# x1 and h2 reloaded and summed by GpSimd during the layers; each group's output turned, added and stored as its chunks end

## The chip, the cores and the metric

The kernel runs on one core of one Trainium2 chip. The metric is the device time of one execution in microseconds (us). Engines: TensorE (PE; its weight loads PEld), VectorE (DVE), ScalarE (ACT), GpSimd (POOL) and SyncE (SP), which here only issues DMAs and waits for them.

## What is computed

A graph network on 3125 nodes of 128 features, with 53125 edges (src, dst, weight). The first block takes the layer norm and ReLU of x, a weighted maximum over incoming edges and a small MLP, and gives x1. The second takes h2, the ReLU of the layer norm of x1, through four rounds of a gated cell, and returns x1 + h2 + the last state:

```python
    x = x + _L0_gnn_ref(h, edge_index, edge_weight, L0_gnn_w1, ...)      # x is x1 from here on
    h = jnp.maximum(_layernorm(x, axis=-1), 0.0)                         # h2
    # _L1_gnn_ref(h, ...):
        x = node_embed                                                   # h2
        for l in range(NUM_LAYERS):                                      # 4
            m = x @ weight[l]
            agg = jax.ops.segment_sum(m[src], dst, num_segments=n_nodes)
            x = _gru_cell(agg, x, w_ih, w_hh, b_ih, b_hh)
        return x + node_embed
    x = x + _L1_gnn_ref(h, ...)
```

## The kernel before

**Tiling.** The 3125 nodes are 25 tiles of 128 (the last has 53 rows), the tiles 7 groups (six of 4 tiles, the last of one). The state is kept as columns, features on partitions, in `xT` (128 x 3200); in the layers it is worked in 7 chunks of 448 columns. Group g covers columns 512 g to 512 g + 511, so it is final when the cell has passed chunk `chunk_of(g)` - 1: chunks 1, 2, 3, 4, 5, 6 and 6 for groups 0 to 6.

**Stages.** `edges` walks the edges and makes `counts`, a matrix of small counts (how many edges go from each node to each node, one byte each), up to about 560 us. `mlp` makes x1 and h2 group by group and stores both to DRAM (`x1_dram`, `h2_dram`); its tiles are `xr` (x1, three group slots), `h2` (three slots), `u_in` and `act1` (two slots each). `layers` then runs from about 614 us on. The tiles of `mlp` stay allocated while `layers` runs, those of `edges` don't.

**A layer.** For each chunk c TensorE multiplies the state's rows (in two parts, `parts`) with the counts of 25 tiles (`agg_pe`, line 1743, 49 matmuls). ScalarE and VectorE widen the byte counts of the next chunk into a ring of five slots (`widen_act`, line 1717, `widen_dve`, line 1723), each slot free again when TensorE has used it. One chunk later TensorE runs six products of the gate (`gate_pe`, lines 1760 to 1765), and ScalarE and VectorE the cell (lines 1780 to 1783 and 1789 to 1799), whose last step, line 1799, writes `xT` and posts `x_new`. TensorE may start gate c only when VectorE has read gate c-1 out of PSUM (`hn_i`, line 1792). Between layers the state is turned back into rows (`m_group_pe`, line 1659).

**The output.** Each engine works through its own list in program order. In the last layer TensorE turns groups 0 and 1 between gates 5 and 6 and the others behind gate 6 (`output_pe`, line 2030), into two PSUM banks by turns. SyncE waits until the last sum has been made, and then loads all of h2 and x1 from DRAM (lines 2013 and 2014) into `rx` and `r1`, which lie in the space of `counts`. VectorE adds each group's transposes to h2 (`output_dve`, line 2040); x1 is added by GpSimd for groups 0 to 4 and by VectorE for 5 and 6 (line 2050), and SyncE stores group after group (line 2020). Before that SyncE's list in the layers is one load of folded weights per layer (`folds_sp`, line 2005), each behind the layer before it.

Of the kernel before, what the change touches and what calls it, by code (L numbers as in the profile page):

```python
# [6 lines left out]
P = 128  # L7
# [55 lines left out]
def gnn_kernel(nc, x, src, dst, edge_weight, w1, b1, w2, b2, eps, weight, w_ih, w_hh, b_ih, b_hh, out):  # L63
# [9 lines left out]
    with ExitStack() as ctx:  # L73
# [29 lines left out]
        with ExitStack() as inner:  # L103
            second, rows_stored, h2, folds = mlp(nc, pl, w, sems, xT, weight, x, h1_dram, run_dram, x1_dram, h2_dram, fold_dram,
                                          shared, banks, inner, "", edge_sems)
            with ExitStack() as innermost:
                first = edges(nc, pl, w, counts, x, src, dst, edge_weight, w1, b1, w2, b2, eps, weight, w_ih, w_hh,
                              b_ih, b_hh, h1_dram, run_dram, banks, innermost, edge_sems, folds)
            with ExitStack() as innermost:
                third, start = layers(nc, pl, w, sems, counts, xT, parts, high, fold_dram, x1_dram, h2_dram, out,  # L110
                                      rows_stored, shared, banks, innermost, "", None, edge_sems, h2)
            run_together(nc, first, second, start, third)
# [900 lines left out]
def mlp(nc, pl, w, sems, xT, weight, x, h1_dram, run_dram, x1_dram, h2_dram, fold_dram, shared, banks, ctx, tag="",  # L1013
# [350 lines left out]
    def mlp_act(act, start=None):  # L1364
# [19 lines left out]
    rows_stored = [(rows_out[g % 3], 2 * total(g, 3)) for g in range(G - 3, G)]  # L1384
    return Stage([ahead_sp, mlp_sp], mlp_pool, mlp_act, mlp_pe, mlp_dve), rows_stored, h2, Folds(
        fold_turned_pe, fold_turned_act, folded_pe, folded_act, folded)
# [203 lines left out]
def layers(nc, pl, w, sems, counts, xT, parts, high, fold_dram, x1_dram, h2_dram, out, rows_stored, shared, banks, ctx, tag="",  # L1590
           one_by_one=None, edge_sems=None, h2=None):

# [5 lines left out]
    def sem(name):  # L1598
        return kept_semaphore(nc, sems, name)

    wide = sb("wide", [P, RING, FIVE, W], F32R)
    fold_now = w["fold_now"]
# [248 lines left out]
    def layer_pe(pe, l, begun, more, output):  # L1851
# [4 lines left out]
        for c in range(1, S):  # L1856
            agg_pe(pe, l, c)
            if c < S - 1:
                gate_pe(pe, l, c - 1)
        if more:  # L1860
            m_groups_pe(pe, l + 1, range(0, 2))
        gate_pe(pe, l, S - 2)
        if more:
            m_groups_pe(pe, l + 1, range(2, early - 1))
        else:
            output(pe, range(0, 2))
        gate_pe(pe, l, S - 1)
        if more:
            m_groups_pe(pe, l + 1, range(early - 1, early))
        else:  # L1870
            output(pe, range(2, G))

    def layer_other(engine, l, begun, more, widen, sums, cell, messages, output):
# [6 lines left out]
        for c in range(1, S):  # L1880
# [6 lines left out]
            if c < S - 1:  # L1887
                cell(engine, l, c - 1)
        if more:
            messages(engine, l + 1, range(0, 2))  # L1890
# [3 lines left out]
        elif output:  # L1894
            output(engine, range(0, 2))
        cell(engine, l, S - 1)
        if more:
            messages(engine, l + 1, range(early - 1, early))
        elif output:
            output(engine, range(2, G))  # L1900

    def layers_pe(pe):
        layer_pe(pe, 0, True, True, None)
        with pe.Fori(1, pl.L - 1) as l:
            layer_pe(pe, l, False, True, None)
        layer_pe(pe, pl.L - 1, False, False, output_pe)

# [92 lines left out]

    def folds_sp(sp):
        for l in range(pl.L):
            if l:
# [3 lines left out]
    def output_sp(sp):  # L2007
        if not one_by_one:
            sp.wait_ge(wide_used, RING + five_of(pl.L, 0, 0))
        for s, n in rows_stored:  # L2010
# [42 lines left out]
    def output_pool(pool):  # L2053
        pool.wait_ge(x1_in, 32)
        for g in range(pooled):
            pool.wait_ge(with_h2, g + 1)
            add_x1(nc.gpsimd, g).then_inc(summed, 1)

    def layers_sp(sp):
        folds_sp(sp)  # L2060
        output_sp(sp)

# [6 lines left out]
    def layers_dve(dve):  # L2069
# [3 lines left out]
        else:  # L2073
            layers_other(dve, widen_dve, None, gate_dve, m_groups_dve, output_dve)

    start = Start(pe_ahead, first_pe, first_dve, act_ahead, dve_ahead, first_act)
    return Stage([layers_sp] if one_by_one else [twins_sp, layers_sp], output_pool, layers_act,
                 general_pe if one_by_one else layers_pe, layers_dve), start


# [22 lines left out]
```

## Time and profile before

| | us |
|---|---|
| median of 3 runs | 1046.32 (1045.83 to 1046.74) |
| the profiled execution | 1045.52 |
| its span | 1043.5 |
| TensorE, VectorE, ScalarE, GpSimd busy | 697.2, 673.2, 657.8, 441.9 |
| period of a chunk in the layers | 14.32 |
| last compute instruction ends | 1032.43 |

The span runs from the first to the last instruction of the profiled execution; its own time is 2.0 us more. TensorE's granted clock is given as a share of its full 2.4 GHz: 0.50 is 1.2 GHz. In timelines xN joins N instructions of one group; what stands in brackets is the idle time ahead of them and who ended it. Idle time of an engine that is not the last to be ready costs nothing. Matmul records overlap, so a pair of 0.91 us may take 0.75 of the chain.

### The profile page before, as it was taken

How to read it: one execution, taken by the hardware profiler on the slowest of the kernel's cores; microseconds unless marked ns; L12 is line 12 of the kernel's file. 1: busy time of each engine (PE TensorE's matmuls, PEld its weight loads, DVE VectorE, ACT ScalarE, POOL GpSimd, SP SyncE). 2: the span in 40 equal slices, each digit the busy share in tenths (PEclk: the TensorE clock that was granted, in tenths of full speed). 3: DMA queues.
4: the chain of work that ended last, by engine and by line, in shares of the span. 5: the costliest groups of instructions: out<-in, count | busy, mean ns of one | idle time of the engine just before them, and what ended most of it. 6: DMA issues, size and time to landing. Idle time of an engine off the chain costs nothing. (4 is left out here: it accounts for less than half of the span.)

```text
span 1043.5 us, 13185 instructions
## 1 busy us (share of the span) xinstructions
PE 697.2 (67%) x2549; PEld 424.8 (41%) x2549; DVE 673.2 (65%) x1837; ACT 657.8 (63%) x1486; POOL 441.9 (42%) x464
## 2 busy tenths in 40 slices
PE   1254445444454444554455899999999999999992
PEld 1011111111111111111112678778877887788771
DVE  8787777777778777787777854446444644464424
ACT  5876666666666666766663786556556655665630
POOL 2777777777777777777777500000000000000002
PEclk9975555555655565665555999999999999999996
DMA  6533333333333333333334520000000000000024
GB/s 184 152 108 105 103 101 103 101 103 109 104 104 101 103 101 103 103 101 103 106 108 125 165 57 1 1 0 9 1 1 0 8 0 0 0 9 1 0 63 123
DMA packets 58997, 74.87 MB, mean 72 GB/s; under 512 B 11425, under 2 KB 36735, under 8 KB 58962
## 3 DMA queue, kind: packets, MB, share of 16 engines
q1 hardware_dynamic: 44722, 45.27, 13.5%
q0 software_dynamic: 14240, 29.19, 10.9%
q8 instruction: 15, 0.25, 0.1%
q14 instruction: 20, 0.16, 0.1%
HBM read 39.67 MB, written 34.58 MB: 71 GB/s over the span
## 5 line engine op out<-in xcount | busy, mean ns | idle before, releaser
L450 POOL DMA_INDIRECT rows<-h_rows,idx x416 | 400.3, 962 | 146.5 <-issue 122.5
L638 PE MATMUL bank<-hot_cnt,hot_src 128*128 128x500 bf16 x416 | 201.7, 586 | 290.0 <-DVE hot_cnt L881 271.3
L1743 PE MATMUL bank<-wide,parts 128*128 128x448 f32 x1372 | 288.3, 368 | 0.9 <-ACT parts L1693 0.5
L1743 PEld LDWEIGHTS bank<-wide,parts 128*128 128x128 f32 x1372 | 256.2, 188 | 25.8 <-issue 7.4
L894 DVE SCALAR_TENSOR_TENSOR xs_run<-xs_run,now,rows 128x128 f32<-128x128 f32 x415 | 141.2, 340 | 112.4 <-ACT rows L577 112.1
L638 PEld LDWEIGHTS bank<-hot_cnt,hot_src 128*128 128x128 bf16 x416 | 27.1, 109 | 454.3 <-DVE hot_cnt L881 206.3
L1717 ACT CAST wide<-counts 128x1344 fp32r<-128x1344 uint8 x140 | 182.3, 1313 | 44.5 <-PE bank L1743 40.5
L2050 POOL TENSOR_TENSOR counts<-counts 128x512 f32<-128x512 f32 x5 | 6.6, 1359 | 432.8 <-DMA counts<-x_rows 432.8
L881 DVE TENSOR_SCALAR hot_cnt<-iota_count,now 128x500 bf16<-128x500 f16 x416 | 144.9, 369 | 0.0
L904 DVE TENSOR_TENSOR counts<-bank,counts 128x500 f32 x208 | 140.2, 674 | 6.5 <-PE bank L638 0.2
L577 ACT ACTIVATE rows<-rows,w_now 128x128 f32<-128x128 f32 x416 | 132.4, 388 | 6.5 <-DMA rows<-h_rows,idx 6.5
L1723 DVE CAST wide<-counts 128x896 fp32r<-128x896 uint8 x140 | 85.0, 624 | 79.2 <-PE bank L1743 79.1
L560 ACT ACTIVATE hot_src<-iota_src,src_now 128x128 bf16<-128x128 bf16 x416 | 131.6, 387 | 3.0
L574 ACT COPY idx<-src_walk 128x4 int32 (+1 forms) x100 | 19.2, 192 | 143.4 <-DMA rows<-h_rows,idx 143.2
L1789 DVE SCALAR_TENSOR_TENSOR shared<-bank,bhhc,shared 128x448 f32<-128x448 f32 x28 | 19.1, 684 | 113.3 <-ACT shared L1780 113.3
L564 ACT ACTIVATE hot_src<-hot_src,ones_col 128x512 bf16<-128x512 bf16 x104 | 75.0, 722 | 3.4
L1780 ACT ACTIVATE shared<-bank,bsum 128x448 f32<-128x448 f32 x28 | 17.7, 633 | 69.8 <-PE bank L1765 69.8
L647 PE MATMUL bank<-dst_walk,at_part 128*128 128x209 f32 x100 | 40.0, 555 | 0.0
L647 PEld LDWEIGHTS bank<-dst_walk,at_part 128*128 128x128 f32 x100 | 33.6, 336 | 9.3 <-issue 6.7
L1783 ACT ACTIVATE shared<-shared,bihc 128x448 f32<-128x448 f32 x28 | 18.7, 670 | 24.8 <-DVE shared L1792 24.8
L1795 DVE TENSOR_TENSOR shared<-xT,shared 128x448 f32<-128x448 f32 x28 | 17.5, 625 | 20.6 <-ACT shared L1783 20.6
L1760 PE MATMUL bank<-shared,fold_now 128*128 128x448 f32 x56 | 25.9, 543 | 5.4 <-DVE shared L1792 5.4
(197 smaller groups left out, 657.4 us busy)
## 6 DMA issues: line engine op xcount, KB each, us to landing
run_rows<-xs_run SPq DMA_DIRECT2D x104, 256.0 KB, 2.1
rows<-h_rows,idx POOLq DMA_INDIRECT x416, 2.5
xs_run<-in_x_dram SPq DMA_DIRECT2D x6, 256.0 KB, 4.3
h_rows<-xs_run SPq DMA_DIRECT2D x6, 256.0 KB
shared<-h_rows SPq DMA_DIRECT2D x6, 256.0 KB, 4.5
xr<-in_x_dram SPq DMA_DIRECT2D x6, 256.0 KB, 4.2
x_rows<-xr SPq DMA_DIRECT2D x6, 256.0 KB, 3.1
h_rows<-h SPq DMA_DIRECT2D x6, 256.0 KB, 2.3
```

Of the source, the lines that this page charges most:

```text
L450: pool.indirect_dma_start(out=rows[:, b, j, :], out_offset=None, in_=h1_dram, in_offset=bass.IndirectOffsetOnAxis(ap=idx[:, b, j:j + 1], a ...
L560: ins = nc.scalar.activation(hot_src[:, u % 2, j, :], iota_src[:, :], ACT.Abs, bias=src_now[:, 4 * (u % DEPTH) + j:4 * (u % DEPTH) + j + 1])
L564: nc.scalar.activation(hot_src[:, u % 2, :, :], hot_src[:, u % 2, :, :], ACT.Relu, bias=ones_col[:, 0:1], scale=-1.0).then_inc(src_ready, 1)
L577: ins = nc.scalar.activation(rows[:, b, j, :], rows[:, b, j, :], ACT.Copy, scale=w_now[:, 4 * b + j:4 * b + j + 1])
L638: mm = nc.tensor.matmul(countP[v][:, 0:TW], hot_src[:, u % 2, 2 * v + j, :], hot_cnt[:, 2 * v + j, :], start=(j == 0), stop=(j == 1))
L647: mm = nc.tensor.matmul(nodeP[:, 0:HALF + 1], at_part[:, h, :], dst_walk[:, h, :], start=(h == 0), stop=(h == 1))
L881: ins = nc.vector.tensor_scalar(hot_cnt[:, j, :], iota_count[:, :], now[:, 1, k:k + 1], None, ALU.is_equal)
L894: nc.vector.scalar_tensor_tensor(out=runs_b[:, u, j, :], in0=runs_b[:, pu, pj, :], scalar=now[:, 2, 4 * u + j:4 * u + j + 1], in1=rows[:, ...
L904: nc.vector.tensor_tensor(win, countP[v][:, 0:TW].rearrange("p (t d) -> p t d", d=WIN), win, ALU.add).then_inc(cnt_added, 1)
L1717: nc.scalar.copy(wide[:, slot_of(c, j), 0:3, :], counts[:, FIVE * j:FIVE * j + 3, c * W:(c + 1) * W]).then_inc(act_wide, 1)
L1723: nc.vector.tensor_copy(wide[:, slot_of(c, j), 3:FIVE, :], counts[:, FIVE * j + 3:FIVE * j + FIVE, c * W:(c + 1) * W]).then_inc(dve_wide, 1)
L1743: mm = nc.tensor.matmul(aP[c % 2][:, 0:W], parts[:, t, k, :], wide[:, slot_of(c, j), t % FIVE, :], start=(t == 0 and k == 0), stop=(t == T ...
```

## The change

`mlp` hands over its tiles `h2`, `xr`, `u_in` and `act1`. In layer 0, once the first gate has been made, SyncE loads x1 and h2 group by group (`rows_again_sp`): x1 into the place that will hold the sum (the slots of `xr` for groups 0 to 2, those of `h2` for 3 to 5, a part of `u_in` for 6), h2 into two staging slots (`act1`). GpSimd adds the staging slot to the sum slot (`rows_sum_pool`). A load waits for the sum two groups before it. Only then SyncE goes on to the weights of layer 1. In the last layer TensorE turns group c-3 behind the sums of chunk c and gate c-1, for c from 3 to 6 (group 3 comes ahead of gate 5), and groups 4 to 6 behind gate 6 (`rows_out_pe`); a group from 2 on waits until VectorE has emptied its bank. VectorE makes one addition per group (`rows_out_dve`), behind cells 2 to 5 for groups 0 to 3, behind cell 6 for the others, and SyncE stores each group as it is posted (`rows_out_sp`). The loads at the end, the additions of x1 and their waits are gone. The variant `one_by_one`, which these inputs don't take, keeps the old way.

```diff
--- before.py
+++ after.py
@@ -101,14 +101,14 @@
         high = sb("high", [P, 2, 4, P], F32)
         shared = sb("shared", [P, 2, 12 * P], F32)
         with ExitStack() as inner:
-            second, rows_stored, h2, folds = mlp(nc, pl, w, sems, xT, weight, x, h1_dram, run_dram, x1_dram, h2_dram, fold_dram,
+            second, rows_stored, kept, folds = mlp(nc, pl, w, sems, xT, weight, x, h1_dram, run_dram, x1_dram, h2_dram, fold_dram,
                                           shared, banks, inner, "", edge_sems)
             with ExitStack() as innermost:
                 first = edges(nc, pl, w, counts, x, src, dst, edge_weight, w1, b1, w2, b2, eps, weight, w_ih, w_hh,
                               b_ih, b_hh, h1_dram, run_dram, banks, innermost, edge_sems, folds)
             with ExitStack() as innermost:
                 third, start = layers(nc, pl, w, sems, counts, xT, parts, high, fold_dram, x1_dram, h2_dram, out,
-                                      rows_stored, shared, banks, innermost, "", None, edge_sems, h2)
+                                      rows_stored, shared, banks, innermost, "", None, edge_sems, kept)
             run_together(nc, first, second, start, third)
 
 
@@ -1382,7 +1382,7 @@
                 s4_act(act, turn - 2)
 
     rows_stored = [(rows_out[g % 3], 2 * total(g, 3)) for g in range(G - 3, G)]
-    return Stage([ahead_sp, mlp_sp], mlp_pool, mlp_act, mlp_pe, mlp_dve), rows_stored, h2, Folds(
+    return Stage([ahead_sp, mlp_sp], mlp_pool, mlp_act, mlp_pe, mlp_dve), rows_stored, (h2, xr, u_in, act1), Folds(
         fold_turned_pe, fold_turned_act, folded_pe, folded_act, folded)
 
 
@@ -1588,7 +1588,7 @@
 
 
 def layers(nc, pl, w, sems, counts, xT, parts, high, fold_dram, x1_dram, h2_dram, out, rows_stored, shared, banks, ctx, tag="",
-           one_by_one=None, edge_sems=None, h2=None):
+           one_by_one=None, edge_sems=None, kept=None):
 
 
     T, last, S, W, G = pl.tiles, pl.last, pl.steps, pl.width, pl.groups
@@ -1598,6 +1598,7 @@
     def sem(name):
         return kept_semaphore(nc, sems, name)
 
+    h2, x1_rows, spare_tile, second_rows = kept or (None,) * 4
     wide = sb("wide", [P, RING, FIVE, W], F32R)
     fold_now = w["fold_now"]
     agg = shared[:, 0, 0:2 * W].rearrange("p (b n) -> p b n", b=2)
@@ -1857,18 +1858,18 @@
             agg_pe(pe, l, c)
             if c < S - 1:
                 gate_pe(pe, l, c - 1)
+            if not more and c >= 3:
+                output(pe, range(c - 3, c - 2))
         if more:
             m_groups_pe(pe, l + 1, range(0, 2))
         gate_pe(pe, l, S - 2)
         if more:
             m_groups_pe(pe, l + 1, range(2, early - 1))
-        else:
-            output(pe, range(0, 2))
         gate_pe(pe, l, S - 1)
         if more:
             m_groups_pe(pe, l + 1, range(early - 1, early))
         else:
-            output(pe, range(2, G))
+            output(pe, range(S - 3, G))
 
     def layer_other(engine, l, begun, more, widen, sums, cell, messages, output):
         if not begun:
@@ -1886,24 +1887,26 @@
                 sums(engine, l, c)
             if c < S - 1:
                 cell(engine, l, c - 1)
+                if output and c >= 3:
+                    output(engine, range(c - 3, c - 2))
         if more:
             messages(engine, l + 1, range(0, 2))
         cell(engine, l, S - 2)
         if more:
             messages(engine, l + 1, range(2, early - 1))
         elif output:
-            output(engine, range(0, 2))
+            output(engine, range(S - 4, S - 3))
         cell(engine, l, S - 1)
         if more:
             messages(engine, l + 1, range(early - 1, early))
         elif output:
-            output(engine, range(2, G))
+            output(engine, range(S - 3, G))
 
     def layers_pe(pe):
         layer_pe(pe, 0, True, True, None)
         with pe.Fori(1, pl.L - 1) as l:
             layer_pe(pe, l, False, True, None)
-        layer_pe(pe, pl.L - 1, False, False, output_pe)
+        layer_pe(pe, pl.L - 1, False, False, rows_out_pe)
 
     def layers_other(engine, widen, sums, cell, messages, output):
         layer_other(engine, 0, ahead, True, widen, sums, cell, messages, None)
@@ -1998,15 +2001,13 @@
         found = [(P, a, min(b, full) - a)] if min(b, full) > a else []
         return found + ([(last, full, 1)] if b > full else [])
 
-    def folds_sp(sp):
-        for l in range(pl.L):
+    def folds_sp(sp, first, end):
+        for l in range(first, end):
             if l:
                 sp.wait_ge(g_ready, S * l)
             sp.dma_start(fold_now.rearrange("p g f -> p (g f)"), fold_dram[l, :, :]).then_inc(fold_in, 16)
 
     def output_sp(sp):
-        if not one_by_one:
-            sp.wait_ge(wide_used, RING + five_of(pl.L, 0, 0))
         for s, n in rows_stored:
             sp.wait_ge(s, n)
         for rows_, dram, s in ((rx, h2_dram, h2_in), (r1, x1_dram, x1_in)):
@@ -2056,9 +2057,79 @@
             pool.wait_ge(with_h2, g + 1)
             add_x1(nc.gpsimd, g).then_inc(summed, 1)
 
+    rows_again = [sem(f"rows_again{i}") for i in range(2)]
+    both_summed = sem("both_summed")
+    out_rows = sem("out_rows")
+
+    def sum_rows(g):
+        if g < 6:
+            return (x1_rows if g < 3 else h2)[:, g % 3, :, :]
+        return spare_tile[:, 0, 0:P].rearrange("p (j f) -> p j f", f=P)
+
+    def staged(g):
+        return second_rows[:, g % 2, :].rearrange("p (j f) -> p j f", f=P)
+
+    def rows_again_sp(sp):
+
+        sp.wait_ge(g_ready, 1)
+        for s, n in rows_stored:
+            sp.wait_ge(s, n)
+        for g in range(G):
+            if g >= 2:
+                sp.wait_ge(both_summed, g - 1)
+            for to, dram in ((sum_rows(g), x1_dram), (staged(g), h2_dram)):
+                for n, a, k in spans(g):
+                    sp.dma_start(to[0:n, 0:k, :], dram[P * a:P * a + n * k, :].rearrange("(t p) f -> p t f", p=n)
+                                 ).then_inc(rows_again[g % 2], 16)
+
+    def rows_out_sp(sp):
+        for g in range(G):
+            sp.wait_ge(out_rows, g + 1)
+            for n, a, k in spans(g):
+                sp.dma_start(out[P * a:P * a + n * k, :].rearrange("(t p) f -> p t f", p=n), sum_rows(g)[0:n, 0:k, :]
+                             ).then_inc(stored, 16)
+        sp.wait_ge(stored, 16 * G)
+
+    def rows_sum_pool(pool):
+        for g in range(G):
+            pool.wait_ge(rows_again[g % 2], 32 * (g // 2 + 1))
+            for n, a, k in spans(g):
+                nc.gpsimd.tensor_tensor(sum_rows(g)[0:n, 0:k, :], sum_rows(g)[0:n, 0:k, :], staged(g)[0:n, 0:k, :], ALU.add
+                                        ).then_inc(both_summed, 1)
+
+    def rows_out_pe(pe, groups):
+        for g in groups:
+            pe.wait_ge(x_new, S * pl.L + chunk_of(g))
+            if g >= 2:
+                pe.wait_ge(out_rows, g - 1)
+            for t in tiles(g):
+                mm = nc.tensor.transpose(mP[g % 2][:, (t - 4 * g) * P:(t - 4 * g + 1) * P],
+                                         xT[:, t * P:(t + 1) * P], w["ident"][:, :])
+            mm.then_inc(turned, 1)
+
+    def rows_out_dve(dve, groups):
+        dve.wait_ge(both_summed, G)
+        for g in groups:
+            dve.wait_ge(turned, g + 1)
+            for n, a, k in spans(g):
+                nc.vector.tensor_tensor(sum_rows(g)[0:n, 0:k, :], mP[g % 2][0:n, 0:k * P].rearrange(
+                    "p (t f) -> p t f", f=P), sum_rows(g)[0:n, 0:k, :], ALU.add).then_inc(out_rows, 1)
+
     def layers_sp(sp):
-        folds_sp(sp)
-        output_sp(sp)
+        if one_by_one:
+            folds_sp(sp, 0, pl.L)
+            output_sp(sp)
+        else:
+            folds_sp(sp, 0, 1)
+            rows_again_sp(sp)
+            folds_sp(sp, 1, pl.L)
+            rows_out_sp(sp)
+
+    def layers_pool(pool):
+        if one_by_one:
+            output_pool(pool)
+        else:
+            rows_sum_pool(pool)
 
     def layers_act(act):
         if one_by_one:
@@ -2071,10 +2142,10 @@
         if one_by_one:
             general_dve(dve)
         else:
-            layers_other(dve, widen_dve, None, gate_dve, m_groups_dve, output_dve)
+            layers_other(dve, widen_dve, None, gate_dve, m_groups_dve, rows_out_dve)
 
     start = Start(pe_ahead, first_pe, first_dve, act_ahead, dve_ahead, first_act)
-    return Stage([layers_sp] if one_by_one else [twins_sp, layers_sp], output_pool, layers_act,
+    return Stage([layers_sp] if one_by_one else [twins_sp, layers_sp], layers_pool, layers_act,
                  general_pe if one_by_one else layers_pe, layers_dve), start
 
 
```

## Rows read from the trace of the kernel before

**Rows 1.** The page, part 1: busy time of each engine, its share, instructions.

```profile
PE 697.2 (67%) x2549; PEld 424.8 (41%) x2549; DVE 673.2 (65%) x1837; ACT 657.8 (63%) x1486; POOL 441.9 (42%) x464
```

**Rows 2.** The timeline in the last layer: start, duration, engine, line [idle before <-releaser].

```profile
975.83 1.16 DVE L1723 CAST wide<-counts 128x896 fp32r<-128x896 uint8 x2
...
979.24 0.63 DVE L1723 CAST wide<-counts 128x896 fp32r<-128x896 uint8 x1 [1.37 <-PE bank L1743]
```

**Rows 3.** The chain that ended last, around the start of layer 3: start, duration, what.

```profile
905.02 0.87 PE bank L1659 x8
...
917.43 0.44 PE bank L1659 x4
...
923.89 0.55 PE bank L1659 x5
```

**Rows 4.** The same chain at the end: last pieces of gates 5 and 6, last transposes.

```profile
1013.40 0.77 PE bank L1765 x2
...
1020.34 0.77 PE bank L1765 x2
...
1026.57 1.96 PE bank L2030 x8
```

**Rows 5.** The timeline of the tail, from the wait for cell 5 on.

```profile
1013.99 1.04 PE L2030 MATMUL bank<-ident,xT 128*128 128x128 f32 x8
...
1016.34 0.99 PE L1760 MATMUL bank<-shared,fold_now 128*128 128x448 f32 x2 [1.32 <-DVE shared L1792]
...
1019.28 1.29 DVE L2040 TENSOR_TENSOR counts<-bank,counts 128x512 f32<-128x512 f32 x2 [0.40 <-DMA counts<-h_rows]
...
1025.19 0.63 DVE L1799 TENSOR_TENSOR xT<-shared 128x448 f32<-128x448 f32 x1
...
1027.69 0.69 DVE L2040 TENSOR_TENSOR counts<-bank,counts 128x512 f32<-128x512 f32 x1 [0.68 <-PE bank L2030]
...
1029.34 1.83 DVE L2050 TENSOR_TENSOR counts<-counts 128x512 f32<-128x512 f32 x1
...
1030.58 1.71 POOL L2050 TENSOR_TENSOR counts<-counts 128x512 f32<-128x512 f32 x1
...
1031.09 0.27 DVE L2040 TENSOR_TENSOR counts<-bank,counts 53x128 f32<-53x128 f32 x1
1031.47 0.96 DVE L2050 TENSOR_TENSOR counts<-counts 53x128 f32<-53x128 f32 x1
```

**Rows 6.** The timeline of the SyncE queue alone: the last stores.

```profile
1032.31 0.92 SPq L2020 DMA_DIRECT2D out_dram<-counts  x2
...
1033.28 0.40 SPq L2020 DMA_DIRECT2D out_dram<-counts  x1
```

**Rows 7.** What the SyncE queue waited for: us in total, times, longest.

```profile
SPq L2005 <- PE bank L1765: 302.9, 3, 104.3
...
SPq L133 <- DMA out_dram<-counts: 3.3, 1, 3.3
```

**Rows 8.** Stretches: length, busy time of each engine, PEclk, DMA share, GB/s.

```profile
391.70:395.00 3.30, 1.24 (x3) 0.13 (x2) 3.28 (x11) 1.50 (x4) 2.39 (x4) 0.50 0.26 76
...
910.40:912.70 2.30, 0.90 (x10) 0.69 (x7) 1.31 (x2) 1.29 (x3) 0.00 (x0) 1.00 0.00 0
...
1022.00:1026.50 4.50, 0.00 (x0) 0.00 (x0) 3.66 (x7) 0.95 (x2) 0.85 (x1) 1.00 0.18 49
1026.60:1028.90 2.30, 2.28 (x9) 1.69 (x9) 1.46 (x3) 0.00 (x0) 2.30 (x3) 0.50 0.40 114
...
1034.00:1035.00 1.00, 0.00 (x0) 0.00 (x0) 0.00 (x0) 0.00 (x0) 0.00 (x0) 0.50 0.99 287
```

**Rows 9.** The page, part 6: DMA issues of 256 KB, median us to landing.

```profile
xr<-in_x_dram SPq DMA_DIRECT2D x6, 256.0 KB, 4.2
```

**Rows 10.** Line 2050 alone: duration ns minimum/median/maximum.

```profile
L2050 POOL TENSOR_TENSOR counts<-counts x5: 1260/1266/1708, 1025.6 to 1030.6; 128x512 f32<-128x512 f32 x5
```

**Rows 11.** The timeline of TensorE in the edge stage.

```profile
391.25 0.68 PE L638 MATMUL bank<-hot_cnt,hot_src 128*128 128x500 bf16 x2 [2.16 <-DVE hot_cnt L881]
```

## The prediction

> **What bounds the kernel now.** I read the page's busy shares first: over the whole span TensorE has 67%, no engine is near full [rows 1], so stages must be told apart. The change touches only the third stage, the four layers from about 614 us on. There TensorE never rests inside a layer: the chain of waits passes through its sums (line 1743) and its gates (lines 1760 to 1765) without a gap, and VectorE, in the same stretch, waits for TensorE before its widening casts, up to 1.37 us at a time [rows 2, 3]. So in the layers whatever is added to TensorE's queue is paid in full, and what is added to VectorE, ScalarE, GpSimd or the DMA queues costs nothing until their waits are used up. At the end it is the other way round. The chain's pieces of the last two gates [rows 4] and the timeline behind them [rows 5] show TensorE waiting: gate 5 ends at 1014.17, gate 6 starts at 1016.34 when VectorE's part of cell 5 is done, gate 6 ends at 1021.11, the cell's seven steps on ScalarE and VectorE last until 1025.82, and from there to 1032.42 there is only the output: VectorE's adds of h2 for groups 2 to 6, TensorE's transposes of groups 4 to 6, and the adds of x1, five of them by GpSimd and two by VectorE. Then SyncE issues the last stores and waits for them [rows 6, 7].
>
> **The step that the change takes out.** After cell 6 the present kernel still owes VectorE five h2 adds and two x1 adds, and GpSimd five x1 adds in a row; the last GpSimd add ends at 1032.29 and VectorE at 1032.43 [rows 5], SyncE issues groups 4 and 5 from 1032.31 and group 6 at 1033.28 [rows 6]. The new kernel has x1+h2 ready in one tile, so a group costs one add out of PSUM, and groups 0 to 3 are finished before cell 6 starts.
>
> New tail, counted from the end of cell 6 (1025.82, the end of line 1799's last row [rows 5]), without any shift at first:
> - Group 4 is complete after chunk 5, so TensorE turns it behind gate 6, inside the cell. VectorE adds it right behind the cell: about 0.69 us [rows 5], to 1026.5.
> - Group 5 needs chunk 6. In the old tail TensorE started 0.15 us after VectorE's release (add of group 2 ends at about 1026.42, 0.69 behind the cell; transposes at 1026.57 [rows 4]) and took 0.98 us for four (the chain has eight in 1.96 [rows 4]) at the half clock [rows 8]. So 1025.82 + 0.15 + 0.98 = 1026.95; VectorE follows 0.14 later, 0.69 for the add: 1027.78.
> - Group 6 is one transpose, ready by then, and one short add, 0.27 us [rows 5]: 1028.1.
> - SyncE issues a store every 0.48 us (two in 0.92, the next 0.97 behind the first [rows 6]): group 5 at 1027.8, group 6 at 1028.28. Before it was 1033.28: **5.0 us earlier**.
> - Landing. Before, the last three stores are queued within 1 us and 512 KB of them pass at 287 GB/s [rows 8]; SyncE waits 3.3 us [rows 7]. With one 256 KB store ahead of the small one instead of two, up to 256 KB / 287 GB/s = 0.9 us less; but the issue of the last one also hides part of it. I take **0.35 us**, bounds 0 and 0.9. What follows on SyncE (the end of the block) stays.
>
> **What the change adds on TensorE.** In the last layer groups 0 to 3 are turned inside the chunk loop: behind gates 2, 3 and 4 and behind the sums of chunk 6, ahead of gate 5. All four lie where TensorE has no idle time. Their price is shown by the same operation in the same stream, line 1659: four for 0.44 us, five for 0.55, eight for 0.87 [rows 3]. 4 x 0.44 = **1.76 us later**. Bounds: 4 x 0.35 = 1.4 if part of the last piece is pipeline overlap, 4 x 0.6 = 2.4 if each of the two new waits and the change of operand stalls the queue a little. The waits themselves are on things long past: group g needs the cell of chunk g+1, which in the present trace ends some 10 us before, and the PSUM bank of group g-2, emptied a chunk (14 us) before. What is taken from TensorE in exchange is worth nothing: the transposes of groups 0 and 1 ran from 1013.99 to 1015.0, inside the wait for cell 5 [rows 5], and those of 2 and 3 inside cell 6.
>
> **What it adds elsewhere.** On VectorE three adds of 0.69 us fall behind cells 2, 3 and 4. Queued behind them are the widening casts of the next chunk, which TensorE needs only after the current sums and the next gate, 12 us later; the 1.37 us waits take up the delay [rows 2]. If that cover were gone it would be 3 x 0.69 = 2.1 us. The fourth, group 3, comes between cells 5 and 6, where two adds stand now (1019.28, both before cell 6 begins [rows 5]); free. On SyncE 14 loads (3.2 MB) are put ahead of the fold load of layer 1. That queue now waits up to 104 us for a layer [rows 7]; at two staging buffers, 1.3 us of GpSimd per group and 4.2 us for a load of this size [rows 9, 10], seven groups take 30 to 40 us. Free; its price with the cover gone would begin only when this exceeds 100 us. The stores of groups 0 to 3 lie behind the last fold load, which left at the start of the last layer. The two big loads behind the last sums disappear: VectorE lost only 0.40 us to them, in a place where it then waits for the gate anyway [rows 5]. Nothing.
>
> The seven GpSimd sums run in layer 0 while VectorE casts. In the old tail VectorE's add of two SBUF tiles took 1.83 us beside GpSimd, whose own went from 1.26 to 1.71 [rows 5, 10], against 0.69 for the same size out of PSUM. So a VectorE instruction may be held for one GpSimd instruction, 1.3 us, seven times in layer 0: 0 to 9 us, all of it against the waits and the 12 us lead of the casts. I take 0. The Trainium skill, in "SBUF — State Buffer", section "SBUF: two separate sides", describes this as an exclusive lock on a port pair that VectorE and GpSimd share, kept for a whole instruction while the other blocks; rows 5 agree (1.83 us), and this rule speaks against the move only if the casts lead by less than an instruction or two.
>
> **Sum**, against the profiled execution: -5.0 -0.35 +1.76 = -3.6 us, so 1045.52 to 1041.9 (the span 1043.5 to 1039.9). The median before, 1046.32, stands 0.8 above the profiled execution; the forecast for the median is 1042.7, or -0.34%.
>
> **Rivals.**
> 1. *TensorE's clock falls in the wait between gates 5 and 6.* Now transposes fill 1.0 of those 2.2 us; in the new kernel TensorE does nothing for the whole 2.17 us. For it: at 391.25 TensorE resumed after 2.16 idle us, and the clock stood at half from about 391.7 [rows 8, 11]. Against it: it has kept the full clock in the layers over idle 1.40 us (stretch 910.4 to 912.7), and in the tail only fell after more than 4 idle us [rows 8]; in the edge stage the engine was sparsely used before, here it comes from 400 us of the layers. Price: gate 6 is 4.77 us at the full clock. Half clock over its first 3 to 4 us costs half of them, 1.7 us: 1044.4. It decides from an idle time that lies somewhere between the 1.40 us that the clock survived and the 2.16 us after which it fell, and the new gap is at the upper end. [...]
> 2. *Slower than before*: the same fall, but for all of gate 6 and the transposes behind it: +4.77, since the half clock has to outlast 9.5 us. 1042.7 + 4.8 = 1047.5, +0.1%; with transposes in the stream at their upper bound (2.4 for 1.76) 1048.1. It turns the sign once more than 3.6 us are lost there. Against it: the gate is dense work, after which the clock came back elsewhere.
> 3. *Less gained in the tail.* If the stores land no sooner, because the 3.3 us are the fixed time of the last small store, -3.2 is left; with 2.4 for the transposes -2.6: 1043.7.
> 4. *More gained*: group 5's transposes at the full clock (0.44 for 0.98), a landing 0.9 shorter, 1.4 for the transposes: 1041.2.
> 5. *The change isn't what it says*: nothing to fear, each add replaces one that the trace shows.
>
> **Chances.** Forecast with its small variations (3 and 4 included) 0.70; rival 1 0.20; rival 2 0.05; something on SyncE or in layer 0 that the trace does not show, up to 9 us, 0.05. Range 1041.0 to 1045.4: it takes in cases 1, 3 and 4 and leaves out rival 2 and the unknown. A measurement of this kernel can tell about 0.2% from no change, 2.1 us, so the line for faster is 1044.2; rival 1 falls half on each side of it. Faster 0.73 (the first case all but whole, a few hundredths of it lost at the line, and some of rival 1), within 0.2% 0.20, slower 0.07.
>
> **What the new profile would show.** Gate 5 ending 1.8 us later than 1014.17, with four transposes (0.44 us) in the chain between line 1743's last sums and the gate, and no new wait of TensorE before gate 5; gate 6 again 2.2 us behind gate 5, its six pairs 0.75 us each (1.5 would be rival 1); behind cell 6 three VectorE adds and nothing of GpSimd; last issue about 2.2 us behind the end of cell 6, where it was 7.5. In layer 0 seven GpSimd sums within some 40 us of 630 and no idle time of TensorE between chunks. What would make it wrong: a clock of 0.50 at gate 6; a wait on TensorE behind a widening cast; a last store that takes its 3.3 us whatever is queued before it.

## The result, and the profile after

| | before | changed |
|---|---|---|
| median of 6 runs each, us | 1046.07 (1044.80 to 1046.90) | 1039.65 (1037.84 to 1042.63) |
| profiled execution, its span | 1045.52, 1043.5 | 1038.96, 1036.9 |

The ratio is 0.9945, 95% interval 0.9932 to 0.9958: 6.4 us less, where 3.6 were forecast, and the time lies below the range that was given. Later comparisons of the same two kernels, on two chips, gave 1039.60 (5 runs) against 1045.84 and 1041.46 (12 runs) against 1045.97, so the medians differ by 4.5 to 6.4 us from one comparison to the next. By the means of all executions (23 of the changed kernel, 72 of the kernel before) it is 1041.0 against 1045.9, 4.9 us less, with a 95% interval of about 0.9 either way.

The page of the changed kernel, part 1, answers to [rows 1]:

```profile
PE 703.1 (68%) x2549; PEld 425.1 (41%) x2549; DVE 674.8 (65%) x1835; ACT 657.5 (63%) x1486; POOL 445.0 (43%) x466
```

The busy times hardly differ, so the page doesn't say where the time went. The chain that ended last shows the loop and the tail (start, duration, what):

```profile
999.54 0.44 PE bank L2106 x4
...
1009.79 0.44 PE bank L2106 x4
...
1013.99 0.77 PE bank L1766 x2
...
1020.93 0.77 PE bank L1766 x2
...
1026.46 1.13 PE bank L2106 x4
```

Each group in the loop costs 0.44 us on the chain, as line 1659 did in [rows 3]. Gate 5 ends at 1014.76, gate 6 at 1021.70: again 6.94 us apart, as in [rows 4]. The timeline of the tail, to be held against [rows 5], and the last store's issue against [rows 6]:

```profile
1016.93 0.99 PE L1761 MATMUL bank<-shared,fold_now 128*128 128x448 f32 x2 [2.19 <-DVE shared L1793]
...
1019.38 0.68 DVE L2115 TENSOR_TENSOR h<-bank,h 128x512 f32<-128x512 f32 x1
...
1026.32 0.68 DVE L2115 TENSOR_TENSOR h<-bank,h 128x512 f32<-128x512 f32 x1
1026.46 1.33 PE L2106 MATMUL bank<-ident,xT 128*128 128x128 f32 x5 [4.34 <-DVE xT L1800]
1027.61 0.69 DVE L2115 TENSOR_TENSOR h<-bank,h 128x512 f32<-128x512 f32 x1 [0.61 <-PE bank L2106]
1028.22 0.27 DVE L2115 TENSOR_TENSOR u_in<-bank,u_in 53x128 f32<-53x128 f32 x1
1028.75 0.36 SPq L2089 DMA_DIRECT2D out_dram<-u_in  x1
```

TensorE's wait before gate 6 is now 2.19 us without work, where [rows 5] had 1.32 behind eight transposes. Behind cell 6 three additions are left. What SyncE waited for (us in total, times, longest), against [rows 7]:

```profile
SPq L2008 <- PE bank L1766: 270.8, 3, 104.3
...
SPq L133 <- DMA out_dram<-u_in: 3.1, 1, 3.1
...
SPq L133 <- PEq L133: 0.2, 1, 0.2
```

The last row was not foreseen. The same view of the kernel before has this, further down than its 3.3 us for the store:

```profile
SPq L133 <- PEq L133: 1.8, 1, 1.8
```

Cut into pieces, from five traces (three of them taken in the experiments below). "Start" is the first gate of layer 0; from it to the first gate of layer 3 it was 313.8 us, and the wait between gates 5 and 6 of the last layer 2.2 us, in each of them.

| trace | start | first gate of layer 3 to end of gate 5 | gate 6 | end of gate 6 to last issue | last issue to end of span |
|---|---|---|---|---|---|
| before, two traces | 624.1, 625.5 | 76.3 | 4.8 | 12.2, 12.3 | 10.2, 9.8 |
| changed, three traces | 622.9, 625.1, 624.1 | 78.0 | 4.8, **6.4**, 4.8 | 7.1 | 8.1, 7.9, 8.1 |

For the first pair of traces: start -1.2, loop +1.75, tail -5.1, behind the last issue -2.1, in all -6.6. The start scatters from one execution to the next: the two traces of before differ in it by 1.4 us, and it runs from 621.6 to 625.8 in the ten traces of kernels that have the reload in layer 0 and leave the turning between the layers as it was, all with the same instructions up to there.

The expectations below were written with other end points than this table: a gate 6 of 4.60 us, 77.87 us to the end of gate 5 and 7.25 us behind gate 6 there are 4.8, 78.0 and 7.1 here.

### The profile page after: what moved, and what is told of

The parts are those of the page before. It is cut to its first block and busy times, and to the rows that moved or that the text cites. A ratio compares the mean times of both kernels' runs of the same rounds, so it can differ in the third digit from the quotient of the medians.

```text
span 1036.9 us, 13193 instructions
## 1 busy us (share of the span) xinstructions
PE 703.1 (68%) x2549; PEld 425.1 (41%) x2549; DVE 674.8 (65%) x1835; ACT 657.5 (63%) x1486; POOL 445.0 (43%) x466
## 5 line engine op out<-in xcount | busy, mean ns | idle before, releaser
L638 PE MATMUL bank<-hot_cnt,hot_src 128*128 128x500 bf16 x416 | 207.4, 602 | 282.4 <-DVE hot_cnt L881 264.9
L1724 DVE CAST wide<-counts 128x896 fp32r<-128x896 uint8 x140 | 87.4, 643 | 75.8 <-PE bank L1744 75.5
L1147 POOL DMA_INDIRECT shared<-run_rows,row_of x25 | 25.9, 1036 | 7.6 <-issue 7.3
```

The source lines that it names most:

```text
L638: mm = nc.tensor.matmul(countP[v][:, 0:TW], hot_src[:, u % 2, 2 * v + j, :], hot_cnt[:, 2 * v + j, :], start=(j == 0), stop=(j == 1))
L1724: nc.vector.tensor_copy(wide[:, slot_of(c, j), 3:FIVE, :], counts[:, FIVE * j + 3:FIVE * j + FIVE, c * W:(c + 1) * W]).then_inc(dve_wide, 1)
```

## The experiments

**Both kernels again.** No edit.

> The kernel before, unchanged, for a second trace. In the first pair of traces the changed kernel is 6.6 us shorter in its span: -1.2 up to the first gate of layer 3 (938.0 against 936.9), +1.8 in the loop, -5.1 from the end of gate 6 to the last store's issue, -0.2 for its landing, and -1.8 from there to the end of the span. Theory A: the first and the last of these are the kernel's own, so this trace has the gate at 938.0 and 6.4 us behind the landing again, each within 0.3. Theory B: they are scatter of an execution, and one or both differ from the first trace by 0.5 us or more. Time by both: about 1046.

Measured: 1045.15 (12 runs) against 1045.84; the first gate of layer 3, at 937.9 in the first trace, now at 939.3; 9.8 us behind the last issue, of them 3.3 for landing and again 1.8. So the start is scatter (theory B) and the 1.8 us belong to the kernel (theory A). The two medians of this same kernel differ by 0.7 us, ratio 0.9993 (0.9984 to 1.0001).

> The changed kernel, unchanged, for a second trace and more times. Theory A: first gate of layer 3 at 936.9 and 4.7 us between landing and end again, time 1039.7, 6.4 below the kernel before. Theory B: the gate anywhere from 936 to 939 and 4.5 to 6.5 us at the end, and the median of the times nearer to 1042 than to 1039.5. By both the loop costs 1.76 us over four groups of transposes and 7.05 us lie between the end of gate 6 and the last issue.

Measured: 1039.60 against 1045.84, and in the trace 7.9 us behind the last issue with 0.2 in the place of the 1.8. So theory B holds for the start, which moved by 2.2 us between the two traces of the changed kernel, and theory A for the end; the median nearer to 1042 that went with theory B did not come. And gate 6 took 6.4 us instead of 4.8, which neither theory had. Stretches of this trace (length, busy times, granted clock, DMA): the wait, and gate 6 in two parts:

```profile
1014.00:1016.90 2.90, 2.89 (x8) 1.14 (x6) 0.00 (x0) 0.00 (x0) 0.00 (x0) 1.00 0.00 0
1017.00:1018.00 1.00, 0.00 (x0) 0.00 (x0) 0.40 (x1) 1.00 (x2) 0.00 (x0) 1.00 0.00 0
1018.00:1019.20 1.20, 0.11 (x1) 0.14 (x2) 0.91 (x2) 0.31 (x2) 0.00 (x0) 0.99 0.00 0
1019.30:1021.00 1.70, 1.70 (x3) 0.85 (x3) 1.26 (x3) 0.34 (x1) 0.00 (x0) 0.50 0.00 0
1021.00:1023.00 2.00, 2.00 (x4) 0.86 (x3) 1.22 (x2) 0.00 (x0) 0.00 (x0) 0.60 0.00 0
1023.00:1025.40 2.40, 2.40 (x8) 1.12 (x7) 0.00 (x0) 0.00 (x0) 0.00 (x0) 1.00 0.39 109
```

TensorE is idle from 1016.9, the clock falls as gate 6 begins and is back at about 1022.6. In the chain of the same trace the first two pairs of the gate take 1.75 and 1.49 us where 0.99 and 0.75 are usual, and the third still 0.94:

```profile
1019.09 1.75 PE bank L1761 x2
1020.84 1.49 PE bank L1762 x2
```

That is rival 1 at its price, 1.69 us. This execution took 1043.11 us, 3.6 us more of span than the first trace: 2.2 of start and 1.7 of clock, less 0.2 at the end.

> The changed kernel, unchanged, for the same chip as the next two. Gates and tail as in its first two traces (77.87 us from the first gate of layer 3 to the end of gate 5, last issue 7.25 us behind gate 6, 8.0 to the end); gate 6 takes 4.60 us, or 6.3 if the clock falls in the wait before it. Median 1039 to 1041, 5 to 6.5 below before.

Measured: 1041.46 (12 runs) against 1045.97, ratio 0.9963 (0.9951 to 0.9976). The pieces of the trace are as expected, gate 6 in 4.8; the gain of 4.5 us is below the 5 to 6.5 expected. The twelve times lie in two heaps, eight from 1039.7 to 1042.2 and four from 1043.9 to 1045.5. The middles of the heaps are 3.7 us apart, more than one fall of the clock costs, and none of the four late executions was traced, so that they are falls is not shown.

**The reload alone.** Output in its old places in the lists:

```diff
-            if not more and c >= 3:
-                output(pe, range(c - 3, c - 2))
...
+        else:
+            output(pe, range(0, 2))
         gate_pe(pe, l, S - 1)
...
-            output(pe, range(S - 3, G))
+            output(pe, range(2, G))
```

(and the same on VectorE).

> Only the reload and the sum by GpSimd are moved into layer 0; the output's steps stand in the lists where they stood before (groups 0 and 1 between gates 5 and 6, the others behind gate 6). Theory 1 (the gain is all in the reload and the missing x1 adds; the chunk by chunk output gives in the tail what it costs in the loop): 1.76 us less in the loop, but VectorE adds groups 2 to 6 behind cell 6 as before, with group 4's transposes behind group 2's add, 1.7 us longer from the end of gate 6 to the last issue (8.8 against 7.05): the time of the changed kernel, within 0.5 us. Theory 2 (turning and adding as the chunks end is what makes the tail short): 3 us or more slower than the changed kernel.

Measured: 1039.62 against 1045.84, ratio 0.9939 (0.9927 to 0.9951), as the changed kernel on that chip. In the trace 76.3 us to the end of gate 5 and 8.3 behind gate 6, where the changed kernel has 78.0 and 7.1: -1.75 and +1.3. That is theory 1. In this trace the clock fell only within the last transposes, eight of which took 1.70 us where [rows 4] has 1.96; with 1.96 it would be +1.5. By the traces, turning the groups as their chunks end costs 0.2 to 0.5 us more than it gives, and the medians don't tell the two kernels apart. The gain of the change is the reload and the x1 additions that are gone.

**The transposes in the wait.** Groups 0 to 3 go into four banks between gates 5 and 6:

```diff
-            output(pe, range(0, 2))
+            output(pe, range(0, 4))
...
-            if g >= 2:
-                pe.wait_ge(out_rows, g - 1)
+            if g == 2:
+                pe.wait_ge(a_out, S * pl.L)
+            if g >= 4:
+                pe.wait_ge(out_rows, g - 3)
...
-                mm = nc.tensor.transpose(mP[g % 2][:, ...
+                mm = nc.tensor.transpose(banks[g % 4][:, ...
```

(from the kernel of the reload alone; VectorE likewise).

> As the changed kernel, but groups 0 to 3 are turned between gates 5 and 6, into four PSUM banks, and added between cells 5 and 6. Theory 1 (TensorE's 2.17 us wait between the gates holds four groups at 0.44 us, 1.76 in all): gate 5 starts 1.76 us earlier, gate 6 is not later behind it, the tail stays: 1.7 us faster than the changed kernel. Theory 2 (the wait is used up, because VectorE's four adds of 0.69 us between the cells, 2.8 us against 3.0 us of idle time, push cell 6, or the transposes push gate 6): between 0 and 1 us faster. The clock at gate 6 stays 1.00 by both.

Measured: 1038.51 against 1045.84, ratio 0.9930 (0.9917 to 0.9943). That is 1.1 us below the changed kernel's 1039.60, less than the 1.7 of theory 1 and just more than the 1 of theory 2, so the times leave it open. The trace shows 76.3 us to the end of gate 5 and gate 6 still 2.2 us behind it, which is theory 1:

```profile
1013.19 1.91 PE L2106 MATMUL bank<-ident,xT 128*128 128x128 f32 x16
...
1015.55 0.99 PE L1761 MATMUL bank<-shared,fold_now 128*128 128x448 f32 x2 [0.45 <-DVE shared L1793]
...
1017.99 1.88 DVE L2115 TENSOR_TENSOR xr<-bank,xr 128x512 f32<-128x512 f32 x3
```

Sixteen transposes fit with 0.45 us to spare, and four additions fit between the cells. Once more, beside the third measurement of the changed kernel:

> Groups 0 to 3 turned in the wait between gates 5 and 6, once more, on the same chip as the changed kernel. Theory 1 (the transposes cost 1.76 us in the loop and nothing in the wait): 76.11 us to the end of gate 5, where the changed kernel has 77.87, and 1.7 to 2.5 us faster in the median. Theory 2 (the earlier difference of 1.1 was scatter of the edge stage): less than 0.8 us apart.

Measured: 1038.23 against 1045.97, and 3.2 us below the changed kernel's 1041.46 of the same comparison, more than the 1.7 to 2.5 expected. 1.75 of it is the loop; the rest would fit the falls of the clock that the filled wait spares (an estimate: 1.7 us in 3 of the 9 empty waits below makes 0.6) and scatter, which the runs don't separate. It is the fastest kernel of the study, 0.9926 (0.9912 to 0.9939) of before.

**What waits at the end of the block.** The 1.8 us that SyncE waits behind its last store are put down to TensorE's queue. But every engine ends the block with a drain, an instruction at line 133, and in the kernel before the view of that line tells more (duration in ns, start):

```profile
L133 POOLq EVENT_SEMAPHORE  x2: 17/17/17, 1038.9 to 1039.0; - x2
L133 ACTq DRAIN  x1: 697/697/697, 1023.2 to 1023.2; - x1
L133 POOLq DRAIN  x1: 10407/10407/10407, 1028.4 to 1028.4; - x1
L133 PEldq DRAIN  x1: 475/475/475, 1028.5 to 1028.5; - x1
```

and of the changed kernel:

```profile
L133 POOLq DRAIN  x1: 7037/7037/7037, 649.8 to 649.8; - x1
```

GpSimd's drain ends at 1028.4 + 10.4 = 1038.8, that is 6.5 us behind its last addition (1030.58 + 1.71 = 1032.29 [rows 5]); in the changed kernel it ends at 656.8, 6.5 us behind the last addition there (650.2). The drains of TensorE, VectorE and ScalarE take 0.5 to 1 us. SyncE's store has landed at 1037.0, before GpSimd's drain is over. So the kernel before would end with GpSimd, not with the store. To test it, one more addition in the changed kernel, released by VectorE's addition of group 4:

```diff
+        pool.wait_ge(out_rows, 5)
+        nc.gpsimd.tensor_tensor(staged(0)[:, 0:4, :], staged(0)[:, 0:4, :], staged(1)[:, 0:4, :], ALU.add
+                                ).then_inc(spare_add, 1)
```

> The changed kernel with one GpSimd addition of 128x512 more, of no use, released when VectorE has added group 4. Theory D (the end of the block waits for GpSimd's drain, which takes 6.5 us from its last operation's end, 1032.29 to 1038.83 in the trace of before and 650.2 to 656.8 in that of after): the operation ends 6.8 us behind gate 6, the drain 13.3 us behind it, where SyncE arrives after 10.7: the part behind the last issue grows from 8.1 to about 10.7 us, and the time by 2.6 us. Theory E (the 1.7 us belong to the two big loads at the end, or to the number of DMAs in flight): nothing changes.

Measured: 1044.32 (10 runs) against 1046.19. GpSimd's addition, its drain, and what SyncE waited for:

```profile
1029.94 1.27 POOL L2101 TENSOR_TENSOR act<-act 128x512 f32<-128x512 f32 x1 [377.43 <-DVE h L2119]
```

```profile
L133 POOLq DRAIN  x1: 7849/7849/7849, 1029.9 to 1029.9; - x1
```

```profile
SPq L133 <- DMA out_dram<-u_in: 3.1, 1, 3.1
SPq L133 <- PEq L133: 2.7, 1, 2.7
```

2.7 us where the changed kernel has 0.2, and 10.7 from the last issue to the end, as theory D has it. The same addition behind group 3 instead (out_rows of 4):

> The same useless GpSimd addition, but released when VectorE has added group 3, 1.6 us before the end of gate 6. Theory D: its drain ends 6.3 us behind gate 6, before SyncE arrives: no change against the changed kernel, 8.1 us behind the last issue. If any GpSimd work in the tail, not its drain, were the cause: 1.7 us or more slower.

Measured: 1041.45 (4 runs) against 1046.19, and in the trace 8.2 us behind the last issue, 0.2 of them the wait. The same instruction 7 us later costs 2.9 us by the medians, 2.5 by the traces, and early it costs nothing at the end of the block. The last test is the kernel before with its additions taken from GpSimd, whose list is then empty:

```diff
-    pooled = G - 2
+    pooled = 0
...
-            if g >= pooled:
+            for i in ((0, 1, 2, 3) if g == 3 else (g,) if g > 3 else ()):
                 dve.wait_ge(x1_in, 32)
                 dve.wait_ge(with_h2, g + 1)
-                add_x1(nc.vector, g).then_inc(summed_late, 1)
+                add_x1(nc.vector, i).then_inc(summed_late, 1)
```

> The kernel before with all x1 additions on VectorE (those of groups 0 to 3 behind the h2 additions of groups 0 to 3), so that GpSimd has nothing to do in the tail. Theory D: GpSimd's drain is over long before, so 8.2 us behind the last issue where before has 10.0; VectorE's part grows, five more additions at 0.7 us alone instead of 1.3 on GpSimd, with the last issue within 1 us of before (12.4 us behind gate 6): 0.8 to 2.5 us faster than before. Theory E: 10 us behind the last issue again, and no faster than before.

Measured: 1043.59 (10 runs) against 1046.19, ratio 0.9974 (0.9965 to 0.9984): 2.6 us faster, though VectorE has five additions more. They cost it little: with GpSimd idle they take 0.63 to 0.69 us each, where [rows 5] had 1.83 beside GpSimd:

```profile
1028.09 2.50 DVE L2050 TENSOR_TENSOR counts<-counts 128x512 f32<-128x512 f32 x4
```

SyncE's wait behind the store is down to 0.2:

```profile
SPq L133 <- PEq L133: 0.2, 1, 0.2
```

The last issue lies 11.9 us behind gate 6 (12.2 before) and 7.7 us before the end (10.2 and 9.8 before). This kernel still has the two big loads at the end, so they were not what held it, and theory E is out. Theory D holds by all three tests.

**The clock in the empty wait.** Eight transposes of no use before gate 6 of the changed kernel:

```diff
+        else:
+            pe.wait_ge(a_out, S * pl.L)
+            for t in range(8):
+                nc.tensor.transpose(aP[t // 4][:, ...], xT[:, ...], w["ident"][:, :])
         gate_pe(pe, l, S - 1)
```

> The changed kernel with eight transposes of no use between gates 5 and 6 (0.87 us), into the banks of the sums, so that the wait is as full as in the kernel before. Theory F (in part of the executions of the changed kernel the clock falls in the empty wait, as in its second trace, where gate 6 took 1.69 us longer): gate 6 always 4.6 us, and a median 0.3 to 0.8 us below the changed kernel's 1039.6, with no times above 1041.5. Theory G (the fall is no matter of what stands in this wait): median 1039.6 and times up to 1043 again.

Measured: 1040.38 against 1046.19, times from 1040.04 to 1041.48, gate 6 in 4.8. There are no late times, as theory F has it, but five runs are few, and the median is not the 0.3 to 0.8 us below 1039.6 that theory F expected. By itself this decides nothing. The other way round, empty waits in all four layers:

```diff
-        if more:
-            m_groups_pe(pe, l + 1, range(2, early - 1))
         gate_pe(pe, l, S - 1)
         if more:
-            m_groups_pe(pe, l + 1, range(early - 1, early))
+            m_groups_pe(pe, l + 1, range(2, early))
```

> The changed kernel with groups 2 and 3 of the next layer's rows turned behind gate 6 also in layers 0 to 2 (on all three engines), so that TensorE stands idle for 2.2 us between gates 5 and 6 in all four layers, not only in the last. Theory F (the clock falls in part of these empty waits, which transposes used to fill): at least one of the four gates 6 takes 6.3 us where it took 4.6, at a clock of 0.50. Theory G (the fall seen once came from something else): all four take 4.6 us, as all twelve gates 6 of layers 0 to 2 did in the traces so far. The rest of a layer's end grows by some 3 us by both, since the next sums wait for the late groups; the time says nothing here.

Measured, in one execution (1070.3 us; the late groups cost far more than expected, some 9 us a layer, and the cause of that stays open): the gates 6 of layers 0 and 1 took 4.8 us, those of layers 2 and 3 6.4. Stretches of layer 2:

```profile
925.00:927.80 2.80, 2.80 (x8) 1.14 (x6) 0.81 (x2) 0.62 (x1) 0.00 (x0) 1.00 0.00 0
928.00:930.20 2.20, 0.01 (x1) 0.04 (x1) 1.31 (x2) 1.28 (x3) 0.00 (x0) 1.00 0.00 0
930.40:933.60 3.20, 3.20 (x6) 1.45 (x6) 1.88 (x3) 0.35 (x1) 0.00 (x0) 0.64 0.00 0
```

That is theory F: the fall comes behind such a wait, and not every time. Over all traces the clock fell at 3 of the 9 waits in which TensorE did nothing for 2.2 us. It fell at none of the 39 that transposes partly filled in layers 0 to 2 of the other thirteen traces, nor at the 8 filled ones of the last layer.

**The clock in cell 6.** The kernel with the transposes in the wait, and 32 more of no use behind group 4's:

```diff
-            output(pe, range(4, G))
+            output(pe, range(4, 5))
+            pe.wait_ge(out_rows, 4)
+            for t in range(32):
+                nc.tensor.transpose(banks[3][:, ...], xT[:, ...], w["ident"][:, :])
+            output(pe, range(5, G))
```

> Groups 0 to 3 turned in the wait between gates 5 and 6, as in the run above that did this, and 32 transposes of no use (3.5 us) on TensorE during cell 6, behind group 4's and into a bank that is free. Theory 1 (what stands last in the tail is group 5's transposes at the half clock, 1.13 us for four against 0.44 to 0.6): the clock stays 1.00 to the end, the last issue 0.5 us earlier behind gate 6 than the changed kernel's 7.25 (6.7), 0 to 0.5 below the kernel without the filling, 1.5 to 2 us below the changed kernel. Theory 2 (the filling delays group 5, or the store's landing is all that counts): no gain over the one without.

Measured: 1038.65 against 1045.97, 2.8 us below the changed kernel and 0.4 above the one without the filling. The clock held, and groups 5 and 6 were turned in 0.77 us instead of 1.33:

```profile
1024.50:1027.00 2.50, 0.77 (x5) 0.53 (x5) 1.63 (x4) 0.00 (x0) 0.00 (x0) 1.00 0.33 87
```

The last issue is 6.6 us behind gate 6 instead of 7.1, but in this trace 8.5 us lie behind it instead of 8.1. The two traces of the kernel without the filling show that this need not be the filling's work. In the first the clock held too, with 0.77 us of transposes and the last issue again 6.6 us behind gate 6; in the second it fell, with 1.33 and 7.1:

```profile
1025.00:1026.00 1.00, 0.77 (x5) 0.53 (x5) 0.85 (x3) 0.00 (x0) 0.00 (x0) 1.00 0.00 0
```

```profile
1026.00:1028.00 2.00, 1.33 (x5) 0.93 (x5) 1.39 (x4) 0.00 (x0) 0.00 (x0) 0.50 0.19 52
```

So the clock at full speed is worth 0.5 us in the tail, as theory 1 has it, but whether the filling keeps it there is not shown by one trace, and the times show no gain.

With the wait between the gates filled there was no late execution in 16 (two measurements of the kernel with the transposes in the wait, one with the filling): all took 1036.9 to 1039.8 us. Of the changed kernel's 23, six lie 1.7 us or more above the rest of their measurement.

## Why the prediction was wrong

**The step that failed** is the sentence at the end of the landing: "What follows on SyncE (the end of the block) stays." It doesn't. SyncE waited 1.8 us behind its last store in both traces of the kernel before, because GpSimd's drain was still running, and 0.2 us in all eleven traces in which that drain was over before the store had landed. With GpSimd's work moved to layer 0, 1.6 us go that the prediction left standing. The rows were there: the view that [rows 7] come from has, further down, 1.8 us more at line 133, which I read as a fixed cost, and the drain stood in the view of line 133. With this term the sum would have been -5.2, and the forecast for the median 1041.1.

**Landing**: taken at -0.35, and found at 3.1 for 3.3 us, -0.2. With the wait that is gone and 0.2 us of scatter behind it, the stretch from the last issue to the end came out at -2.0, by the means of two and three traces.

**Tail**: -5.0 forecast, -5.1 measured. The total hides small errors against each other: group 5's transposes took 1.13 us, not 0.98, but TensorE began them 0.04 us behind the cell and VectorE followed 0.02 behind them, where 0.15 and 0.14 were taken.

**Loop**: 1.76 forecast, 1.75 measured, 0.44 a group in the chain, no new wait. One reading ahead of it was too strong: TensorE does rest inside a layer, 1.3 to 1.4 us between gates 5 and 6, and the run with the transposes in the wait shows that this place would have held all four groups.

**Elsewhere at nothing**: right. VectorE's additions behind the cells, the fold load behind 14 others (the sums were done by about 650, and SyncE's longest wait for a layer is 104.3 as in [rows 7]) and the seven GpSimd sums cost no time on the path: 313.8 us from the first gate of layer 0 to that of layer 3 in all the traces of kernels whose layers 0 to 2 are unchanged. The sums did hold VectorE, though: see below.

**Rival 1**, given one chance in five at 1.7 us, is real: it cost 1.69 us in one of the five traces of kernels with this wait in the last layer alone, and the clock fell in two of four waits where they were made in every layer. It is no other case of the forecast but a part of the mean of this kernel, some 0.6 us by 3 falls in 9 waits (an estimate from few). The trace of the first comparison had none of it.

**The measured 6.4** is larger than what the pieces give: 1.75 - 5.1 - 2.0 = -5.3 us, less some 0.6 that the clock takes back, so about 4.7. The means of all executions, 4.9 with 0.9 either way, agree with that. The 1.7 us more of the first comparison, and the 4.5 of the one of twelve runs, lie on both sides of it; the start of the layers, which moved between 621.6 and 625.8 us from trace to trace, is large enough for such differences in medians of five or six runs. That the stage before the layers is itself a little faster with the changed kernel (a start at 624.0 in three traces, 624.8 in two of before) is neither shown nor excluded. So the missed wait accounts for 1.6 us of the error, and the rest of the distance from the forecast in the first comparison was chance as far as is known. Chance went the other way too: the measurement of twelve runs, 1041.46, lies inside the stated range, though the same wait is missing from the sum.

## What to carry to other kernels

Before a tail is costed, read every engine's drain at the end of the block, not only the wait that the chain names: an engine that did a little work late can hold the end, by 1.6 us here and by 2.5 in the test, and then the work should be done early or by another engine, even a busier one. Work that TensorE must do beside its stream belongs into a wait that it has anyway: here sixteen transposes cost nothing there, and the clock held in every wait filled in this way, while the same transposes a few microseconds earlier cost their full 0.44 us a group. Where two parts of a change go together, run each alone: here the second part, output as the chunks end, was worth nothing.

## What the runs showed of the hardware that was not expected

GpSimd's drain at the end of the block ended 6.5 us behind the end of its last addition, whether that was early or late (1032.29 to 1038.8 in the kernel before, 650.2 to 656.8 in the changed one, 1031.2 to 1037.75 with the late addition). The drains of TensorE, VectorE and ScalarE lasted 0.3 to 1.2 us in all traces.

In layer 0 of the changed kernel VectorE's casts of 128x896 took up to 1719 ns where their median is 627 (line 1724, duration minimum/median/maximum):

```profile
L1724 DVE CAST wide<-counts x140: 614/627/1719, 569.5 to 995.1; 128x896 fp32r<-128x896 uint8 x140
```

In the kernel before the longest was 629. Between 630 and 660, where the GpSimd sums run, VectorE was busy for 16.68 us where before had 13.01; its waits took that up. The longest cast was held by 1.1 us, close to the 1.3 us of a GpSimd sum.
